# A Mamba, mixture-of-experts and FFN block on one core: products in halves, additions around a tile's transpose, B spread last

**Profiler page.** One profiled execution on the slowest core, in us unless ns is written; L12 is line 12 of the kernel. 1 busy time (PEld: TensorE's weight loads), 2 busy tenths in 40 slices (PEclk: granted clock), 3 DMA queues, 4 the chain that ended last, 5 costly groups with the idle time before them and its releaser, 6 DMA issues. The chain is left out here.

```text
span 1196.0 us, 14723 instructions
## 1 busy us (share of the span) xinstructions
PE 936.4 (78%) x4488; PEld 593.2 (50%) x4488; DVE 868.8 (73%) x1265; ACT 533.7 (45%) x1159; POOL 579.9 (48%) x449
## 2 busy tenths in 40 slices
PE   3467667887987999799979897999889878767714
PEld 1022233566555655565646654665556556666501
DVE  2286988888889689969897889888997984333210
ACT  1534534535553546454554555465536433422301
POOL 1164557345664367545664556456744672231041
PEclk9678889999999999899989999999999999998956
DMA  4110113446444445443444435345444463464400
GB/s 117 36 62 36 54 45 129 138 162 204 140 146 155 141 135 191 146 158 126 162 165 162 161 135 188 133 153 181 143 158 155 163 202 124 142 214 152 126 29 9
DMA packets 81536, 160.72 MB, mean 134 GB/s; under 512 B 12337, under 2 KB 55442, under 8 KB 81458
## 3 DMA queue, kind: packets, MB, share of 16 engines
q1 hardware_dynamic: 77362, 151.38, 38.2%
q0 software_dynamic: 4096, 8.40, 2.2%
HBM read 143.35 MB, written 16.38 MB: 134 GB/s over the span
## 5 line engine op out<-in xcount | busy, mean ns | idle before, releaser
L556 POOL TENSOR_TENSOR hc<-h,c_rows 128x1024 f32<-128x1024 f32 x128 | 306.6, 2395 | 310.2 <-DVE h L1002 263.6
L1002 DVE TENSOR_TENSOR_SCAN h<-decay,carry,bank 128x512 f32<-128x512 f32 x256 | 327.5, 1279 | 25.6 <-ACT decay L586 0.9
L827 PE MATMUL bank<-hc,ident 128*128 128x512 f32 x512 | 266.8, 647 | 0.0
L994 DVE TENSOR_TENSOR bank<-dx,bank 128x512 f32<-128x512 f32 x256 | 177.2, 692 | 48.9 <-PE bank L771 40.7
L790 PEld LDWEIGHTS bank<-xsT,w_tile 128*128 128x128 f32 x960 | 130.1, 206 | 117.6 <-issue 108.3
L790 PE MATMUL bank<-xsT,w_tile 128*128 128x128 f32 x960 | 144.7, 298 | 51.7 <-DVE th_gate L1011 38.7
L586 ACT ACTIVATE decay<-delta,a_neg 128x512 f32<-128x512 f32 x256 | 169.4, 713 | 0.4 <-DVE delta L1183 0.3
L1011 DVE SCALAR_TENSOR_TENSOR th_gate<-th_gate,bank 128x512 f32<-128x512 f32 x120 | 81.2, 676 | 107.2 <-ACT th_gate L617 106.3
L617 ACT ACTIVATE th_gate<-bank 128x512 f32<-128x512 f32 x120 | 71.5, 596 | 179.3 <-PE bank L790 178.9
L827 PEld LDWEIGHTS bank<-hc,ident 128*128 128x128 f32 x512 | 105.0, 206 | 82.9 <-issue 76.7
L801 PE MATMUL bank<-xsT,w_tile 128*128 128x128 f32 x960 | 134.5, 286 | 0.0
(11 more groups left out here) (157 smaller groups left out, 1066.5 us busy)
## 6 DMA issues: line engine op xcount, KB each, us to landing
w_tile<-in_L_attn_experts SPq DMA_DIRECT2D x120, 768.0 KB, 4.4
c_rows<-c_dram SPq DMA_DIRECT2D x64, 512.0 KB, 5.1
xs<-xs_dram SPq DMA_DIRECT2D x120, 64.0 KB, 3.9
ys_dram<-ys SPq DMA_DIRECT2D x120, 64.0 KB, 4.1
x_in<-in_L_attn_hidden_states SPq DMA_DIRECT2D x8, 256.0 KB, 2.9
out<-y_out SPq DMA_DIRECT2D x8, 256.0 KB, 2.4
xs_dram<-h SPq DMA_DIRECT2D x2, 960.0 KB, 6.4
xs_dram<-hn,slot POOLq DMA_INDIRECT x64
```

The costliest lines, as they stand in the source:

```text
L556: pool.tensor_tensor(out=hc[:, n % 2, :, :], in0=h[:, n % 2, :, :], in1=c_rows[:, m % 2, n % 2 * T:(n % 2 + 1) * T].unsqueeze(1).to_broadc ...
L827: last = pe.matmul(state_bank[half][:, :], ident[:, :], hc[:, n % 2, half, :], start=False, stop=(n == NS - 1))
L994: dve.tensor_tensor(out=u_bank[:, :], in0=dx[q][:, half, :], in1=b_bank[:, :], op=ALU.mult).then_inc(u_ready, 1)
L1002: dve.tensor_tensor_scan(out=h[:, n % 2, half, :], data0=decay[:, n % ND, half, :], data1=u_bank[:, :], initial=carry[q][:, n, half:half + ...
```

**Old kernel.**

| what | before |
|---|---|
| time, median of 3 | 1198.95 us |
| profiled execution: its time / its span | 1197.71 / 1196.0 us |
| granted TensorE clock, mean | 0.916 of full speed |
| TensorE busy | 936.4 us (78%) |
| VectorE busy | 868.8 us (73%) |
| GpSimd busy | 579.9 us (48%) |
| ScalarE busy | 533.7 us (45%) |
| from 560 to 680 us: TensorE / VectorE / GpSimd busy | 106.74 / 102.42 / 67.30 of 120 us |

**Reference program.**

```python
# Mamba
xz = rmsnorm(x) @ in_proj_w;  xi, z = split(xz)
xi = silu(causal_conv(xi, 4 taps) + conv_b)
dt, Bm, Cm = split(xi @ x_proj_w)
delta = softplus(dt @ dt_proj_w + dt_proj_b);  A = -exp(A_log)
for t:                                        # h: (B, 256, 16)
    h = exp(delta[t] * A) * h + (delta[t] * xi[t]) * Bm[t]
    y[t] = sum over n of h[..., n] * Cm[t, n]
h1 = x + ((y + D_skip * xi) * silu(z)) @ out_proj_w
# experts, top 2 of softmax(router)
g = rmsnorm(h1);  top_w, sel = top_k(softmax(g @ router_w), 2)
moe = sum over e of w_e * ((silu(g @ Wg[e]) * (g @ Wu[e])) @ Wd[e])
x2 = layernorm(x + h1 + moe)
# low-rank FFN
out = layernorm(x2 + gelu(x2 @ U1 @ V1 + b1) @ U2 @ V2 + b2)
```

**Modification.** GpSimd's product of h with C, and two of its products in stage A, are made as two of 128x512, one for each half; each half of the first waits for its own scan and releases by itself. h has three buffers and hc four, numbered over all chunks, so the waits for a free buffer lie one and two states further back. On TensorE the addition for a state stays in the odd unit, but its first half now stands ahead of the tile's transpose and its second half behind it; the spread of B moves from the odd unit to the end of the even unit before, behind the tile's products. The split of B and C into bfloat16 terms drops one copy and works on fewer rows (the terms lie in reverse order). The GELU on ScalarE moves from unit 8 to unit 9.

```diff
--- before.py
+++ after.py
@@ -50,6 +50,8 @@
 NT = NJ * TOPK + NE - 1
 NB = 5
 NW = 3
+NHB = 3
+NC_BUF = 4
 LAG = 20
 EPS = 1e-5
 
@@ -66,7 +68,7 @@
     "C_last": 0, "C_gate": 2, "B_init": 3, "C_squares": 5, "C_norm": 6, "C_route": 9, "C_choose": 10, "C_expo": 10, "C_slots": 11,
     "C_weigh": 12, "C_scatter": 12,
     "E_gather": 22, "E_combine": 28,
-    "F_act": 8, "F_norm": 21,
+    "F_act": 9, "F_norm": 21,
     "A_load": 7, "A_squares": 10, "A_norm": 11, "A_silu": 18, "A_one": 19, "A_gate": 20,
     "A_split": 24, "A_soft": 25, "A_delta": 27, "A_dx": 27, "C_store": 28, "C_rows": 29,
 }
@@ -184,7 +186,6 @@
         bc = [sb(f"bc{q}", [3 * 2 * NS, T], BF16) for q in range(2)]
         bc_full = th_z[0:3 * 2 * NS, 0, :]
         bc_rest = th_z[0:3 * 2 * NS, 1, :]
-        bc_mid = sb("bc_mid", [3 * 2 * NS, T], BF16)
         bc_rest2 = tokens[0:3 * 2 * NS, :, :].rearrange("p j d -> p (j d)")
         dt_raw = work[:, 0:NH, :]
         dt_soft = work[:, NH:, :]
@@ -192,9 +193,9 @@
         dx = [sb(f"dx{q}", [P, NH, T]) for q in range(2)]
 
         decay = sb("decay", [P, ND, NH, T])
-        h = sb("h", [P, 2, NH, T])
+        h = sb("h", [P, NHB, NH, T])
         carry = [sb(f"carry{q}", [P, NS, NH]) for q in range(2)]
-        hc = sb("hc", [P, 2, NH, T])
+        hc = sb("hc", [P, NC_BUF, NH, T])
         c_rows = sb("c_rows", [P, 2, 2 * T])
         c_dram = [nc.dram_tensor(f"c_dram{q}", (NS // 2, 2 * T), F32, kind="Internal").ap() for q in range(2)]
         gated = sb("gated", [P, NH, T])
@@ -358,7 +359,7 @@
             def store_c(s):
 
                 sp.wait_ge(misc_taken, s.misc("A_BC") + 1)
-                wait(sp, hc_ready, s.count("A", NS, -2))
+                wait(sp, hc_ready, s.count("A", NS * NH, -2 * NH))
                 sp.dma_start(c_dram[s.parity("A")].rearrange("m (n t) -> (m n) t", t=T),
                              bc_full[NS:2 * NS, :]).then_inc(c_stored, 16)
 
@@ -367,7 +368,7 @@
                 if m == 0:
                     sp.wait_ge(c_stored, s.count(stage, 16, 16))
                 else:
-                    wait(sp, hc_ready, s.count(stage, NS, 2 * m - 2))
+                    wait(sp, hc_ready, s.count(stage, NS * NH, (2 * m - 2) * NH))
                 sp.dma_start(c_rows[:, m % 2, :],
                              c_dram[s.parity(stage)][m:m + 1, :].to_broadcast([P, 2 * T])).then_inc(c_loaded[m % 2], 16)
 
@@ -537,25 +538,31 @@
 
                         q = s.parity("A")
                         pool.wait_ge(th_one_ready, s.count("A", 1, 1))
-                        pool.tensor_tensor(out=gate_z[q][:, :, :], in0=th_z[:, :, :], in1=gate_z[q][:, :, :],
-                                           op=ALU.mult).then_inc(gate_z_ready, 1)
+                        for half in range(NH):
+                            gate = pool.tensor_tensor(out=gate_z[q][:, half, :], in0=th_z[:, half, :],
+                                                      in1=gate_z[q][:, half, :], op=ALU.mult)
+                        gate.then_inc(gate_z_ready, 1)
                     if s.has("A") and k == WHEN["A_dx"]:
                         q = s.parity("A")
                         pool.wait_ge(delta_ready, s.count("A", 1, 1))
-                        pool.tensor_tensor(out=dx[q][:, :, :], in0=delta[q][:, :, :], in1=act_x[:, :, :],
-                                           op=ALU.mult).then_inc(dx_ready, 1)
+                        for half in range(NH):
+                            product = pool.tensor_tensor(out=dx[q][:, half, :], in0=delta[q][:, half, :],
+                                                         in1=act_x[:, half, :], op=ALU.mult)
+                        product.then_inc(dx_ready, 1)
 
             def multiply_c(s, n):
 
                 m = n // 2
-                pool.wait_ge(scanned, s.count("B", NS * NH, (n + 1) * NH))
                 if n % 2 == 0:
                     pool.wait_ge(c_loaded[m % 2], s.count("B", 16 * NS // 4, 16 * (m // 2 + 1)))
 
-                wait(pool, added, s.count("B", NS, n - 1))
-                pool.tensor_tensor(out=hc[:, n % 2, :, :], in0=h[:, n % 2, :, :],
-                                   in1=c_rows[:, m % 2, n % 2 * T:(n % 2 + 1) * T].unsqueeze(1).to_broadcast([P, NH, T]),
-                                   op=ALU.mult).then_inc(hc_ready, 1)
+                wait(pool, added, s.count("B", NS, n + 1 - NC_BUF))
+                total = s.count("B", NS, n)
+                for half in range(NH):
+                    pool.wait_ge(scanned, s.count("B", NS * NH, n * NH + half + 1))
+                    pool.tensor_tensor(out=hc[:, total % NC_BUF, half, :], in0=h[:, total % NHB, half, :],
+                                       in1=c_rows[:, m % 2, n % 2 * T:(n % 2 + 1) * T],
+                                       op=ALU.mult).then_inc(hc_ready, 1)
 
             pool.wait_ge(mamba_weights, 16 * N_MAMBA)
             run_pipeline(pool, iteration)
@@ -598,7 +605,8 @@
             def keep_carry(s, stage, n):
                 q = s.parity(stage)
                 act.wait_ge(scanned, s.count(stage, NS * NH, (n + 1) * NH))
-                act.activation(carry[q][:, n, :], h[:, n % 2, :, T - 1], ACT.Copy).then_inc(carried, 1)
+                act.activation(carry[q][:, n, :], h[:, s.count(stage, NS, n) % NHB, :, T - 1],
+                               ACT.Copy).then_inc(carried, 1)
 
             def tile_output(s, stage, g):
                 i = tile_at(g, 3)
@@ -820,29 +828,38 @@
                     last = pe.matmul(state_bank[half][:, :], skip_diag[:, half, :], act_x[:, half, :], start=True, stop=False)
                 last.then_inc(y_init, 1)
 
-            def add_state(s, stage, n):
-
-                pe.wait_ge(hc_ready, s.count(stage, NS, n + 1))
-                for half in range(NH):
-                    last = pe.matmul(state_bank[half][:, :], ident[:, :], hc[:, n % 2, half, :], start=False,
-                                     stop=(n == NS - 1))
-                last.then_inc(added, 1)
+            def add_state(s, k, half):
+
+                if k % 2 == 0:
+                    return
+                if s.has("B") and k > 1:
+                    stage, n = "B", k // 2 - 1
+                elif s.has("C") and k == WHEN["C_last"] + 1:
+                    stage, n = "C", NS - 1
+                else:
+                    return
+                pe.wait_ge(hc_ready, s.count(stage, NS * NH, n * NH + half + 1))
+                add = pe.matmul(state_bank[half][:, :], ident[:, :], hc[:, s.count(stage, NS, n) % NC_BUF, half, :],
+                                start=False, stop=(n == NS - 1))
+                if half == NH - 1:
+                    add.then_inc(added, 1)
 
             def iteration(s):
                 for k in range(UNITS):
+                    if s.has("B") and k == WHEN["B_init"]:
+                        start_states(s)
+                    add_state(s, k, 0)
                     for stage, g in (("tail", k + UNITS), ("D", k)):
                         if s.has(stage):
                             tile_first(s, stage, g)
-                    if s.has("B"):
-                        if k % 2 == 1 and k < UNITS - 1:
-                            spread_b(s, "B", (k + 1) // 2)
+                    add_state(s, k, 1)
                     if s.has("A") and k == UNITS - 1:
                         spread_b(s, "A", 0)
                     for stage, g in (("tail", k + UNITS), ("D", k)):
                         if s.has(stage):
                             tile_second(s, stage, g)
-                    if s.has("C") and k == WHEN["C_last"] + 1:
-                        add_state(s, "C", NS - 1)
+                    if s.has("B") and k % 2 == 0 and k < UNITS - 2:
+                        spread_b(s, "B", k // 2 + 1)
                     if s.has("C"):
                         q = s.parity("C")
                         if k == MISC["C_out"]:
@@ -853,10 +870,6 @@
                                     last = pe.matmul(misc_tok[:, j, :], gated[:, half, j * P:(j + 1) * P],
                                                      w_out[:, half, :], start=(half == 0), stop=(half == NH - 1))
                             last.then_inc(misc_filled, 1)
-                    if s.has("B") and k == WHEN["B_init"]:
-                        start_states(s)
-                    if s.has("B") and k % 2 == 1 and k > 1:
-                        add_state(s, "B", k // 2 - 1)
                     if s.has("C"):
                         q = s.parity("C")
                         if k == MISC["C_T"]:
@@ -997,9 +1010,9 @@
                     dve.wait_ge(u_ready, s.count("B", NS * NH, n * NH + half + 1))
 
                     if half == 0:
-                        wait(dve, carried, s.count("B", NS, n - 1))
-                        wait(dve, hc_ready, s.count("B", NS, n - 1))
-                    dve.tensor_tensor_scan(out=h[:, n % 2, half, :], data0=decay[:, n % ND, half, :], data1=u_bank[:, :],
```

(10 more changed lines are left out.)

**Predicted.** VectorE and TensorE were taken to share the bound, so it counted what VectorE's waits could lose: 34 us in 700, about 36 over all chunks, with 12 returned: 1199 - 36 + 12 = 1175 us, range 1153 to 1198.

**Effect.** The kernel now needs 2.6% less time.

The changed kernel takes 1166.76 us, the kernel before 1197.81 us in the same session: ratio 0.9742, 95% interval 0.9714 to 0.977, 31 us less. The profiled execution has a span of 1165.5 us (before 1196.0 us).

A forecast was written before the change was run, and what follows sets the result against it.

The forecast's parts named there:

- nothing from either: GpSimd's product in two pieces takes about as long, and its buffers hardly held anybody: 0 us from the pieces or the buffers.
- The step on TensorE's order: TensorE's queue: earlier spread of B 13 us off, filled gap before the transpose 8 us off, 12 us of waits returned.
- 13 us off for the spread of B: VectorE's 19.9 us of waits for the spread: issued at the end of the even unit, it is mostly there in time.
- 8 us off the wait for the gate's tanh: VectorE's 31.7 us of waits hang on TensorE, where one addition now fills the 38.9 us gap waiting for ys.
- the returned time: TensorE: the spread now stands before the misc work and waits for VectorE's second product; 12 us given back, a guess.
- a rival: Earlier spread delays TensorE's misc work, later GELU the FFN's product at unit 11: about 1.5 us lost per chunk, 1210 us; slower: 0.10.
- The step on the GELU: ScalarE: the GELU at unit 9 stands behind the router's logits, so all 12.9 us of VectorE's wait for them go.

**Why the time was in the range and the reasoning was not right.**

The forecast was 1175 us, range 1153 to 1198; measured were 1166.76 us against 1197.81 us. The sign and the size came out, the main cause did not. That the time lies in the range is luck: the forecast took 24 us off, all of it through the order on TensorE and the GELU, and these, with the new buffers and the split and without the halves, gave nothing (1194.53 us against 1192.07 us, ratio 0.9997); the halves, put at nothing, made the gain.

**The main cause.** The gain comes from cutting GpSimd's products into two. With that alone in the kernel before, it took 1166.25 us where the kernel before took 1192.07 us (ratio 0.9765); without it, with all the rest of the change, the gain was gone. VectorE instructions that read two SBUF tiles waited for the end of the GpSimd instruction that was running, and the profile books that wait as busy time: weight, a product of 128x8 elements, took 1.96 us where its shortest instance took 0.166 us, and ended 0.02 us behind GpSimd's product. With the halves alone VectorE's busy time fell from 868.8 to 839.8 us, its idle time stayed (327.2 and 324.8 us), and the span fell by 31.4 us. Somewhat under half of the fall in busy time (13.0 of 29.0 us) comes with the cut alone; the rest comes with the earlier start, since the first half then runs beside VectorE's second scan, which it does not hold up: with halves that both waited for both scans, busy was 855.8 us and the ratio 0.99. Which of the three products that were cut matters was not tried; the one with C is by far the longest (306.6 us before, the other two 20.6 and 18.9 us).

**The step that failed: "nothing from either".** I counted only what VectorE's waits could lose, and gave GpSimd's two pieces no price, with the reason that the same elements take about as long in two pieces. That is nearly true (2 x 1286 against 2395 ns), but it was not the question, which was what a GpSimd instruction does to VectorE: the gain lay in VectorE's busy time (868.8 to 839.8 us with the halves alone) and in no wait on the list. The profile of before had the answer: weight with 128x8 elements at a mean of 1735 ns, and act_x with 128x512 at a mean of 1624 ns, its shortest instance at 665 ns. The same step said that the buffers hardly held anybody. GpSimd did wait 46.1 us before for TensorE's addition ahead of its products, but no wait of VectorE for the product with C shows in any run, so this part was not refuted.

**The step on TensorE's order: right at its own place, wrong in its sum.** I took 13 us off for the spread of B and measured 18.5 us less in the stretch from 300 to 1000 us (19.9 to 1.4). I took 8 us off the wait for the gate's tanh; it rose by 37.8 us there (31.7 to 69.5). I put the returned time at 12 us, a guess, and it was too small: the order alone gave back more than it won and made the kernel slower, 1204.41 us against 1192.07 us (1.0083). TensorE's spread then waits longer for VectorE's second product (59.9 to 89.9 us over the span) with the transposes and the misc products queued behind it; VectorE's waits for the gate's tanh grew by 22.5 us, and those for delta's input and for the output product by 13.3 us, against 24.1 us won at the spread. I had named a rival in which the earlier spread holds up TensorE's misc work and the later GELU holds up the FFN's product, for 1210 us. Its first half came true by itself (1204.41 us), and the halves outweigh it; its second half has no run of its own.

**The step on the GELU.** I took off all 12.9 us of VectorE's wait for the router's logits, as the GELU no longer stands ahead of them on ScalarE; in the changed kernel the wait was 12.7 us. With the old order on TensorE and all else changed it was 6.5 us over the whole span, where before had 16.6. With the new order it was 18.6 us, and 14.0 us with the GELU, the buffers and the split added. So the GELU's move probably took off some of it (it was never run alone), and the new order put as much back; why is open.

**What is left open.** Buffers, split and GELU give back about 1% when the new order is in the kernel (ratio 0.9742 with them and 0.9846 without; with GpSimd's products whole, 0.9997 and 1.0083), and nothing that shows without the new order (0.9789 with, 0.9765 without). Which of the three does it was not tried one by one; VectorE's busy time and its wait for the logits fall in both pairs, by 6 to 7 us and 4 to 5 us, which speaks for the split and the GELU rather than the buffers. Whether the new order, which costs 0.8% alone, costs anything in the full change is not settled either: with the old one put back the ratio was 0.9789 (0.9722 to 0.9855), with the new one 0.9742 (0.9714 to 0.977).

**What to carry to other kernels.**

A VectorE instruction whose mean is many times its shortest instance may be held and not slow: look in the timeline for a GpSimd instruction that ends with it or shortly before, and count that time as a wait that might be removed. Where VectorE has little room, try cutting long GpSimd instructions, and starting them while VectorE works on PSUM, even if GpSimd itself has time to spare and gets slower by it. Less busy time on VectorE is not a gain by itself: without the halves, the rest of the change took 11.1 us off it, but its waits grew by 12.7 us and the kernel was no faster. A matmul moved forward in TensorE's queue brings its wait with it: what stands behind it waits too, so the price is read from the queue behind it and not from the wait that it ends.

**What the runs showed of the hardware.**

- A small VectorE product of two SBUF tiles (weight, 128x8) that fell into a GpSimd product ended 0.02 us behind it (430.72 and 430.70 us; with halves 417.94 and 417.92 us). A large one (delta, 128x1024) ended 1.09 us behind it, about its own unheld length of 1.20 us. The time held counts as VectorE's busy time. The other way round, GpSimd's product took 3.25 us instead of 2.34 behind a delta that was not held. A cast of a 96x512 tile from float32 to bfloat16, one input, was held too: 2.45 us in one instance of before, 0.42 us in the shortest, mean 1186 ns, against 661 ns with the halves. The Trainium skill, "SBUF — State Buffer", section "Who interferes with whom", counts casts among the instructions that can take both ports; by that rule, the trace agrees.
- Between two halves of GpSimd's product that stand directly behind each other a held VectorE instruction can be let in: weight ended 1.30 us after the first half started, with 2.49 us for both. It is not always: four of eight instances of delta waited for both halves (3.72 us, recorded from 0.14 us ahead of the first).
- Scans and products with one input in PSUM were not slowed: 1279 ns in the kernel before and 1280 ns with the halves alone, where GpSimd's first half runs beside the second scan; 692 ns for the product in both.
- Two GpSimd products of 128x512 took 2 x 1286 ns, one of 128x1024 took 2395 ns: going by these mean durations, cutting costs 0.18 us a product; GpSimd's busy time on it rose by 19.7 us, and the kernel got faster all the same.
